# A decoder layer on one core: normalised rows transposed last in a step, statistics in the next step, 64-row weight products

**Profiler page.** One profiled execution on the slowest core, in us unless ns is written; L12 is line 12 of the kernel. 1 busy time (PEld: TensorE's weight loads), 2 busy tenths in 40 slices (PEclk: granted clock), 3 DMA queues, 4 the chain that ended last, 5 costly groups with the idle time before them and its releaser, 6 DMA issues.

```text
span 288.3 us, 6304 instructions
## 1 busy us (share of the span) xinstructions
PE 251.7 (87%) x2146; PEld 227.8 (79%) x2146; DVE 206.0 (71%) x518; ACT 173.6 (60%) x547; POOL 134.2 (47%) x202
## 2 busy tenths in 40 slices
PE   8878989996998999999798896699969999799791
PEld 7656779985887878888587785599959998799691
DVE  5865856777676886677775678848897769876862
ACT  2457676775784768877588655257635775344351
POOL 4113643524381247632758533576626545552432
PEclk9999999999999999999999999579995999999996
DMA  5990015255157002300305003400000000000000
GB/s 166 232 260 2 12 29 158 82 122 156 49 140 245 0 3 84 87 0 2 84 15 155 2 5 88 144 21 2 2 3 2 22 2 0 20 1 2 10 10 18
DMA packets 24999, 17.58 MB, mean 61 GB/s; under 512 B 4286, under 2 KB 24008, under 8 KB 24392
## 3 DMA queue, kind: packets, MB, share of 16 engines
q1 hardware_dynamic: 23352, 16.66, 22.1%
q10 hardware_dynamic: 1616, 0.53, 0.9%
HBM read 11.69 MB, written 5.25 MB: 59 GB/s over the span
## 4 chain that ended last, share of the span: by engine, by line
PE 44%; DVE 23%; ACT 10%; issue 7%; DMA 7%; POOL 6%; SPq 1%; ACTq 1%; POOLq 0%; DVEq 0%
PE bank L1251 8%; PE bank L1032 8%; PE bank L1034 7%; PE bank L1033 7%; ACT EX L638 5%; PE bank L1235 5%; PE bank L1038 3%; DVE PTs L924 2%; DVE SG L866 2%; DMA WQ<-in_L_attn_Wq 2%; DMA QP<-q_rows 2%; PE bank L1208 2%; PE bank L1120 2%; DVE NMX L847 2%; POOL EX L488 1%
## 5 line engine op out<-in xcount | busy, mean ns | idle before, releaser
L488 POOL TENSOR_TENSOR EX<-EX,RCP 128x512 f32<-128x512 f32 x32 | 33.5, 1048 | 74.7 <-DVE RCP L972 74.6
L638 ACT ACTIVATE EX<-bank,NMX 128x128 f32<-128x128 f32 x128 | 45.1, 368 | 12.3 <-DVE NMX L847 12.1
L1251 PE MATMUL bank<-WD,HT 128*128 128x128 f32 x256 | 37.5, 292 | 3.6 <-ACT WY L631 3.1
L596 ACT ACTIVATE Th<-bank 128x512 fp32r<-128x512 f32 x32 | 19.1, 598 | 31.3 <-PE bank L1034 31.0
L1251 PEld LDWEIGHTS bank<-WD,HT 128*128 128x128 f32 x256 | 33.5, 204 | 4.2 <-issue 3.5
L618 ACT ACTIVATE SG<-bank 128x512 f32<-128x512 f32 x32 | 19.2, 599 | 27.2 <-PE bank L1034 27.1
L1235 PE MATMUL bank<-VP,PTs 128*128 128x128 f32 x256 | 34.6, 278 | 0.0
L866 DVE SCALAR_TENSOR_TENSOR SG<-SG,bank 128x512 f32<-128x512 f32 x32 | 21.8, 682 | 17.0 <-ACT SG L618 17.0
L497 POOL TENSOR_TENSOR Z<-WY,Z 128x256 f32<-128x256 f32 x28 | 20.5, 732 | 26.8 <-ACT WY L631 26.6
L1235 PEld LDWEIGHTS bank<-VP,PTs 128*128 128x128 f32 x256 | 31.1, 192 | 0.0
L631 ACT ACTIVATE WY<-bank,WT 128x128 f32<-128x128 f32 x64 | 19.9, 367 | 15.8 <-DVE WT L832 14.2
(11 more groups left out here) (177 smaller groups left out, 761.2 us busy)
## 6 DMA issues: line engine op xcount, KB each, us to landing
k_rows<-KT SPq DMA_DIRECT2D x12, 192.0 KB, 2.6
KP<-k_rows SPq DMA_DIRECT2D x4, 576.0 KB
q_rows<-QT SPq DMA_DIRECT2D x12, 192.0 KB, 2.4
QP<-q_rows SPq DMA_DIRECT2D x4, 576.0 KB
GUD<-in_L_ffn_gate_w SPq DMA_DIRECT2D x4, 256.0 KB, 5.5
GUD<-in_L_ffn_up_w SPq DMA_DIRECT2D x4, 256.0 KB, 4.5
GUD<-in_L_ffn_down_w SPq DMA_DIRECT2D x4, 256.0 KB, 4.6
WV<-in_L_attn_Wv SPq DMA_DIRECT2D x1, 512.0 KB, 10.7
```

Of the source, the lines that this page charges most:

```text
L488: g.tensor_tensor(e, e, RCP[:, n % 4, :, None].broadcast_to([P, HU, P]), ALU.mult).then_inc(s["p_norm"], 1)
L638: ins = a.activation(EX[:, n % 3, j * P:(j + 1) * P], bank[S_BANK[n % 2]][:, j * P:(j + 1) * P], ACT.Exp, bias=NMX[:, n % 4, j:j + 1], acc ...
L1251: ins = mm(to[:, h2 * D:(h2 + 1) * D], HT[:, f % 2, i, h2 * P:(h2 + 1) * P], WD[:, e, i, :], start=i == 0, stop=i == 1)
```

**Old kernel.**

- median of 3 runs: 289.24 us (287.53 to 289.33)
- profiled execution: 290.39 us, span 288.3 us
- mean granted TensorE clock: 0.962
- PE busy: 251.7 us (87%)
- DVE busy: 206.0 us (71%)
- ACT busy: 173.6 us (60%)
- POOL busy: 134.2 us (47%)
- chain that ended last, by engine: PE 44%, DVE 23%, ACT 10%, issue 7%, DMA 7%, POOL 6%

**Computes.**

```python
def self_attention(x, gamma, beta, Wq, Wk, Wv, Wo):        # 16 heads of 64
    n = layernorm(x) * gamma + beta                        # over rows of 128
    scores = einsum(heads(n @ Wq) * 64**-.25, heads(n @ Wk) * 64**-.25)
    return merge(softmax(scores) @ heads(n @ Wv)) @ Wo

def cross_attention(context, x, b, seq_len):               # 16 heads of 8, no projections
    k, v = split(context, 2)
    logits = einsum(heads(x) * 8**-.5, heads(k)) + b - 1e12 * (key index >= seq_len)
    return merge(softmax(logits) @ heads(v))

def experts(x, router_w, gate_w, up_w, down_w):            # 8 experts, inner size 256, top 2
    p = softmax(x @ router_w.T)
    w = top-2 of p, divided by their sum
    return sum(w[e] * ((silu(x @ gate_w[e].T) * (x @ up_w[e].T)) @ down_w[e].T) for e in range(8))

x = layernorm(x + self_attention(x, ...))
x = layernorm(x + cross_attention(context, x, b, seq_len))
x = layernorm(x + experts(x, ...))
```

**Patch.** The transposes of normalised rows (qt after the first norm, x2t after the second) become late items: on TensorE they come after the step's other products, and on ScalarE and VectorE their copies come after the other work. The statistics of the first norm move from the end of step Y_STEP to the head of the next step on VectorE; the normalised rows QTN are written at the head of the step after that, and X1 later in it. In the second norm the sums on GpSimd move to the head of their step, the statistics to the end of the same step, the reciprocal root to the next step, and the rows and their transpose to the one after. The experts start one step earlier (F0), and the router with them. The weight products use 64 rows of both operands, without the zeroed block-diagonal copies: each product of two heads is four matmuls of 64 rows into two banks, and each bank is evicted by itself.

```diff
-F0 = NU + 3
+F0 = NU + 2
-RT_STEP = lambda g: X2_STEP(GB * g + 1) + 2
+RT_STEP = lambda g: X2_STEP(GB * g + 1) + 1
+END_STEP = lambda g: F0 + E * (g + 1) + (1 if g == NG - 1 else 2)
...
-    0: [("m", 2), ("wv", 0)],
-    1: [("wk", 3), ("wq", 3), ("o", 0)],
-    2: [("m", 3), ("xt", 1)],
-    3: [("o", 1)],
+    0: [("m", 4), ("m", 5), ("wv", 0)],
+    1: [("wk", 3), ("wq", 3), ("o", 0), ("o", 1)],
+    2: [("m", 6), ("m", 7), ("xt", 1)],
+    3: [("o", 2), ("o", 3)],
...
-    out += [("qt", g) for g in range(NG) if Q_STEP(g) + 1 == n]
-    out += [("x2t", b) for b in range(B) if X2_STEP(b) + 1 == n]
...
+def late_items(n):
+
+    return [("qt", g) for g in range(NG) if Q_STEP(g) + 1 == n] + [("x2t", b) for b in range(B) if X2_STEP(b) == n]
...
         out += [("st", m) for m in range(NU) if ST_STEP(m) == n]
+        out += late_items(n)
         out += [("sx", x) for x in xs[1:]]
...
-            g.memset(WOBD[:, :, :, :], 0.0).then_inc(s["wo_zeroed"], 1)
...
-            v.memset(WQBD[:, :, :, :], 0.0).then_inc(s["wq_zeroed"], 1)
...
             def queries_turned(u):
                 dve.wait_ge(s["wq_full"], u + 1)
-                dve.wait_ge(s["wq_zeroed"], 1)
-                for j in range(2):
-                    ins = v.tensor_scalar(WQBD[DH * j:DH * j + DH, 2 * u:2 * u + 2, j, :],
-                                          shared("wq", u)[DH * j:DH * j + DH, 0:2 * D].rearrange("p (c d) -> p c d", c=2),
-                                          float(DH) ** -0.5, None, ALU.mult)
-                ins.then_inc(s["wq_done"], 1)
+                v.tensor_scalar(WQT[:, 2 * u:2 * u + 2, :], shared("wq", u)[:, 0:2 * D].rearrange("p (c d) -> p c d", c=2),
+                                float(DH) ** -0.5, None, ALU.mult).then_inc(s["wq_done"], 1)
...
-            def weight_product(to, u, wt, bd):
-                for j in range(2):
-                    c = 2 * u + j
-                    ins = mm(to[:, 2 * D * j:2 * D * (j + 1)], wt[:, c, :],
-                             bd[:, c, :, :].rearrange("p j d -> p (j d)"), start=True, stop=True)
-                return ins
+            def weight_products(kind, i, wt, other, full):
+
+                to = room(kind, i), room(kind, i + 1)
+                for half in range(2):
+                    for j in range(2):
+                        c, r = i + half, slice(DH * j, DH * j + DH)
+                        ins = mm(to[j][:, D * half:D * half + D], wt[r, c, :], other[r, c, :], start=True, stop=True)
+                        if half:
+                            ins.then_inc(full, 1)
...
+                for grp in range(NG):
+                    if Y_STEP(grp) + 1 == n:
+
+                        dve.wait_ge(s["y_added"], grp + 1)
...
+                    if Q_STEP(grp) + 1 == n:
+
+                        dve.wait_ge(s["rstd_y"], grp + 1)
...
                 for b in range(B):
-                    if PXS_STEP(b) + 2 == n:
+                    if PXS_STEP(b) + 1 == n:
 
                         dve.wait_ge(s["sums_added"], b + 1)
                         link(v.bn_stats(TST[:, :], Y2[:, b % 2, :]))
...
                     ins.then_inc(s["pv_full"], 1)
+                for kind, i in late_items(n):
+                    setup(kind, i)
                 for x in xs[1:]:
                     cross_scores(x)
```

More of the change, by code:

```diff
@@ L78 @@
     -1: [],
-    0: [("m", 2), ("wv", 0)],
-    1: [("wk", 3), ("wq", 3), ("o", 0)],
-    2: [("m", 3), ("xt", 1)],
-    3: [("o", 1)],
+    0: [("m", 4), ("m", 5), ("wv", 0)],
+    1: [("wk", 3), ("wq", 3), ("o", 0), ("o", 1)],
+    2: [("m", 6), ("m", 7), ("xt", 1)],
+    3: [("o", 2), ("o", 3)],
     4: [("wv", 1)],
-    5: [("o", 2)],
-    6: [("o", 3)],
+    5: [("o", 4), ("o", 5)],
+    6: [("o", 6), ("o", 7)],
     8: [("xt", 2)],
@@ L94, in setup_items @@
     out += [("mx", b) for b in range(B) if MX_STEP(b) == n]
-    out += [("qt", g) for g in range(NG) if Q_STEP(g) + 1 == n]
     out += [("rt", g) for g in range(NG) if RT_STEP(g) == n]
-    out += [("x2t", b) for b in range(B) if X2_STEP(b) + 1 == n]
     return out + [("w", i) for i in range(NW) if W_STEP(i) == n]
+def late_items(n):
+    return [("qt", g) for g in range(NG) if Q_STEP(g) + 1 == n] + [("x2t", b) for b in range(B) if X2_STEP(b) == n]
 def scores(n):
     return [x for x in range(NU) if SX_STEP(x) == n]
-BEFORE = [("wk", 0), ("wq", 0), ("xt", 0), ("m", 0), ("wk", 1), ("wq", 1), ("t", 0), ("t", 1), ("m", 1), ("wk", 2),
-          ("wq", 2)]
+BEFORE = [("wk", 0), ("wq", 0), ("xt", 0), ("m", 0), ("m", 1), ("wk", 1), ("wq", 1), ("t", 0), ("t", 1), ("m", 2),
+          ("m", 3), ("wk", 2), ("wq", 2)]
 def bank_order():
@@ L219, in decoder_layer @@
         WVT = at("WVT", 156, [P, 8, D])
-        WQBD = at("WQBD", 160, [P, 8, 2, D])
-        WOBD = at("WOBD", 168, [P, 8, 2, D])
+        WQT = at("WQT", 160, [P, 8, D])
+        WOC = at("WOC", 168, [P, 8, D])
         WH = [at("WGh", 140, [D, E, FI], F32R), at("WUh", 156, [D, E, FI], F32R)]
@@ L288, in decoder_layer @@
         names = """gb_in wv_in wo_in ck_in cv_in rw_in rows_in
-            ident wq_zeroed wo_zeroed ones_ready consts stats_x rstd_x xhat_done dve_link pool_link
+            ident ones_ready consts stats_x rstd_x xhat_done dve_link pool_link
             wk_full wq_full xt_full m_full wv_full o_full wkt_done wq_done xtf_done
@@ L324, in emptied, with heads @@
             return s[name], i + 1
+        def heads(i):
+            u, j = divmod(i, 2)
+            return slice(HU * u + j, HU * u + HU, 2)
         def t_out(T, t):
@@ L341, in _ @@
             sp.dma_start(WV[:, :], wv).then_inc(s["wv_in"], 16)
-            sp.wait_ge(s["wo_zeroed"], 1)
-            for j in range(2):
-                sp.dma_start(WOBD[DH * j:DH * j + DH, :, j, :],
-                             wo.rearrange("(c j p) n -> j p c n", j=2, p=DH)[j]).then_inc(s["wo_in"], 16)
+            sp.dma_start(WOC[:, :, :], wo.rearrange("(c p) n -> p c n", p=P)).then_inc(s["wo_in"], 16)
             sp.dma_start(CK[:, :, :], ctx_in[:, :, 0:D].rearrange("b s d -> s b d")).then_inc(s["ck_in"], 16)
@@ L431, in _ @@
                 for grp in range(NG):
-                    if F0 + E * (grp + 1) + 3 == n:
+                    if END_STEP(grp) + 2 == n:
                         for b in range(GB * grp, GB * grp + GB):
@@ L472, in _ @@
             for n in range(STEPS):
+                for b in range(B):
+                    if PXS_STEP(b) + 1 == n:
+                        pool.wait_ge(s["px_read"], b + 1)
+                        part = lambda p: PXS[:, b % 2, :, p * XH:(p + 1) * XH]
+                        num = NUM[:, :].rearrange("q (h d) -> q h d", h=H)
+                        link(g.tensor_tensor(num, part(1), part(2), ALU.add))
+                        link(g.tensor_tensor(num, num, part(0), ALU.add))
+                        pool.wait_ge(s["num_done"], b + 1)
+                        link(g.tensor_tensor(num, num, XR[:, :, None].broadcast_to([P, H, XH]), ALU.mult))
+                        if b >= 2:
+                            pool.wait_ge(s["x2_normed"], b - 1)
+                        g.tensor_tensor(Y2[:, b % 2, :], NUM[:, :], X1[:, b, :], ALU.add).then_inc(s["sums_added"], 1)
                 for grp in range(NG):
@@ L477, in _ @@
                         g.tensor_tensor(YRS[:, :], YVE[:, :], HALF[:, 0:GB], ALU.pow).then_inc(s["rstd_y"], 1)
[L478 to L483, removed]
                 if n < NU:
@@ L498, in _ @@
                                     (Z if e else X2)[:, bs, :], ALU.add).then_inc(s["y_acc"], 1)
+                for b in range(B):
+                    if X2_STEP(b) - 1 == n:
+                        pool.wait_ge(s["var_ready"], b + 1)
+                        g.tensor_tensor(TRS[:, b % 2:b % 2 + 1], TVE[:, b % 2:b % 2 + 1], HALF[:, 0:1],
+                                        ALU.pow).then_inc(s["rstd_ready"], 1)
                 for b in range(B):
@@ L548, in _ @@
                         g.tensor_tensor(part(2), src, part(1), ALU.subtract).then_inc(s["vparts_ready"], 1)
[L549 to L561, removed]
                 if n == 1:
@@ L564, in _ @@
                 for grp in range(NG):
-                    if F0 + E * (grp + 1) + 2 == n:
+                    if END_STEP(grp) + 1 == n:
                         pool.wait_ge(s["last_var"], grp + 1)
@@ L590, in product_high @@
                 act.wait_ge(s["m_full"], u + 1)
-                a.activation(Mh[:, HU * u:HU * u + HU, :], shared("m", u)[:, :].rearrange("p (h d) -> p h d", h=HU),
+                a.activation(Mh[:, heads(u), :], shared("m", u)[:, 0:2 * D].rearrange("p (h d) -> p h d", h=2),
                              ACT.Copy).then_inc(s["mh_done"], 1)
@@ L600, in _ @@
             product_high(0)
+            product_high(1)
             keys_turned(1)
@@ L603, in _ @@
             t_high(1)
-            product_high(1)
+            product_high(2)
+            product_high(3)
             keys_turned(2)
@@ L653, in _ @@
```

(110 more changed lines are left out.)

**Forecast.** The prediction took TensorE to bound the kernel in its dense middle, with gains in its waits at a few places. Terms: 289.2 - 5 + 1 - 3 - 0.5 - 0.5 = 281.2 us; it predicted 281.5 us, range 276 to 287.5.

**Effect.** Slower: a run takes 2.8% more time than it did.

The kernel became slower: 297.98 us (296.78 to 299.11, 4 runs) against 289.28 us (287.53 to 294.22, 4 runs), a ratio of 1.0278 with a 95% interval of 1.0225 to 1.0331. The ratios here are worked out from fast runs alone, so they need not be the quotient of the two medians. The profiled execution took 296.78 us, its span 295.0 us.

What follows compares the result with a forecast made beforehand.

Steps and rivals of the forecast that it cites:

- Half of 10.2 us of waiting for normalised rows comes back, -5: TensorE's waits for QTN (4.8 us) and X2 (5.4 us): late transposes and a split statistics chain recover about half, -5 us.
- The late transpose of the first norm delays the query rows' DMA, +1: First query rows come part of a step later; TensorE already waits 2.6 us for their DMA; charged +1 us.
- One nearly empty step of the seam goes, -3: Seam between attentions and experts, 6.0 us idle at 165 to 190 us: experts start one step earlier, -3 us.
- the clock stays up, -0.5: Granted TensorE clock, 0.63 at the seam: less idling may keep it up, counted as -0.5 us.
- Setup, -0.5: Setup blocks on the chain: one full-width query scaling (0.86 to about 0.38 us), less about 0.2 us for M evictions; -0.5 us.
- The way to slower, at 293 us: Late copies free shared banks late, 1.5 us per group of four; late query rows stall scores 2 us; slower 0.06.

**Why the prediction was wrong.**

It forecast 281.5 us in a range of 276 to 287.5; measured were 297.98 us, a ratio of 1.0278. The main cause is where the transpose of the second norm's rows went: into the step in which VectorE writes these rows, where TensorE, which runs ahead, must wait for VectorE to catch up. Moved so in the kernel before, with nothing else, it made that kernel 299.25 us, 8.5 us more (ratio 1.0356); set back to the next step, beside experts and router at their old step, it took the time from 290.11 to 280.84 us. The second cause, of 7 to 8 us, is the router's and experts' start one step earlier: with both put back alone, the kernel took 290.11 us (ratio 1.0031). This was measured with the transpose late; what the earlier start costs without that is not known.

Point by point:

- **Half of 10.2 us of waiting for normalised rows comes back, -5.** This is the step that failed. The prediction took both transposes as moved later. That is so for the first norm's: it stays in its step and goes to the end, and TensorE's wait for its rows fell from 4.8 to 1.0 us (to 2.3 to 3.6 us in other kernels with it there). The second norm's went to the end of the step before its old one, and so nearer to the rows it reads: its wait rose from 5.4 to 8.4 us, though the statistics come earlier. Earlier statistics did not bring the rows earlier, as VectorE writes the rows behind the expert's two products of that step. The earlier statistics had a price of their own: VectorE waited 1.82 us for GpSimd's sums of the same step, and TensorE 3.4 us behind it (0.89 us in the kernel before). With the rows written at the head of the step, and the transpose as late as the change has it, the kernel took 289.99 instead of 297.98 us.
- **The late transpose of the first norm delays the query rows' DMA, +1.** No wait for that DMA is left on TensorE (2.6 us before). At softmax unit 27 the kernel after leads by 6.05 us, more than the prediction had counted for both norms. The lead came almost all in three jumps, of 2.18, 1.21 and 2.58 us at the units 11, 19 and 27, in whose steps the kernel before writes the first norm's rows; no run put this part back alone.
- **One nearly empty step of the seam goes, -3, and the clock stays up, -0.5.** The step went, and at the first expert it was worth 2.3 us: it began at 166.72 us, against 169.00 us with router and experts at their old step. By expert 8 this was gone (201.40 and 201.38 us), and by expert 24 it was a lag of 5.5 us (267.26 and 261.75 us). The prediction priced the step that is removed, and not what moves into the steps that stay: the second expert met the last residual sum (a new wait of 3.1 us), and the routing on VectorE moved in ahead of the next rows. With the router alone left earlier the kernel took 294.15 us, about half way between 290.11 and 297.98 us; by which waits each half costs its part stays open. The mean clock fell from 0.962 to 0.949 instead of rising, but more than half of that fall lies between 20 and 40 us (0.83 against 1.00), far ahead of the experts.
- **Setup, -0.5.** The query scaling halved (0.86 to 0.42 us a block), the split product fell from 1.03 to 0.71 us, and the first product that needs a finished weight product (M) began at 10.57 instead of 11.07 us, as forecast. What is left of it at the end can't be told: with the same setup code the granted clock between 20 and 30 us was 0.66 in some profiles (that of the kernel after among them) and 1.00 in others, worth some 1.5 us.
- **The way to slower, at 293 us.** The direction that it named came, by another way. It had late copies free the shared banks late in every step; with the copies just as late, but the rows earlier, 8.0 us came back. The chance given to slower, 0.06, was far too low for a change that moves a reader next to its writer.

The change holds a faster kernel: with the second norm's transpose in the step after its rows, and experts and router at their old step, the rest of it gave 280.84 us, a ratio of 0.9735 (0.9649 to 0.9821).

**What to carry to other kernels.**

When an item moves in a software pipeline, count its distance from its producer in steps and in the producer's order, not only its place in its own engine's step: an engine that issues in order and runs ahead loses its lead at the first read of something that a slower engine writes in the same step, here up to 3.5 us at one place. When a stage starts one step earlier, list what each other engine then does in the same step; the seam that disappears is visible in the profile, the steps that become fuller are not. A wait removed on its own may reappear at the next item: two of the waits that looked like the price here gave nothing for certain when taken away.

**What the runs showed of the hardware.**

VectorE's EL took 2.66 us in the kernel after, where it mostly takes 0.67 to 0.69 us (11 of 16 times). Its timeline together with GpSimd's:

```profile
225.51 0.42 POOL L523 TENSOR_TENSOR MXT<-MR,MXT 16x128 bf16<-16x128 f32 x1
225.61 2.66 DVE L957 TENSOR_TENSOR EL<-E,EH 128x512 f16<-128x512 f32 x1
225.90 1.14 POOL L536 TENSOR_TENSOR EL<-E,EH 128x512 f16<-128x512 f32 x1
227.01 0.71 POOL L510 TENSOR_TENSOR Z<-WY,Z 128x256 f32<-128x256 f32 x1
```

It ended at 228.27 us, 0.55 us after GpSimd's third operation in a row, which is nearly its own length: it seems to have stood still while GpSimd worked. The Trainium skill, page "SBUF — State Buffer", section "SBUF: two separate sides", states that a VectorE operation with two SBUF inputs and a GpSimd operation that reads SBUF take a shared port pair in turn, the later one blocked for the whole instruction. The trace agrees in this place, over three GpSimd operations.

The 64-row products ran faster than the 128-row ones of the same number of columns, 0.71 against 1.03 us for the product of four heads. The kernel before, then the kernel after:

```profile
12.59 1.03 PE L1044 MATMUL bank<-WQBD,WKT 128*128 128x256 f32 x4
...
12.16 0.71 PE L1058 MATMUL bank<-WQT,WKT 64*128 64x128 f32 x8
```

The Trainium skill, page "TensorEngine Tiling (Array Packing)", section "Overview", gives up to 2x as the theoretical speedup for a contraction of at most 64 rows. Here it was 1.03 / 0.71 = 1.45x, for products into two banks in turn.
